# A graph network's edge pass: each read-back bucket loaded in two halves, around the edge data

### What is the reference?

```python
x = sp(atomic_embedding)                       # softplus
g = f_ij @ Wg.T                                # [400000, 64] -> [400000, 128]
u = sp(x @ Wi.T + bi)
msg = sp(x[idx_j] @ Wj.T + bj) * g
u = u + jax.ops.segment_sum(msg, idx_i, num_segments=x.shape[0])
```

### What was edited?

A bucket's load becomes two, rows 0 to 3 and rows 4 to 7 of every partition. The first half is issued between the group's row of node numbers and its attributes, the second where the whole load stood. The wait for the slot stands before the first half. VectorE waits for 32 counts per bucket instead of 16. After the chunks the two halves are issued one after the other.

```diff
-                    def load_back(n, slot):
+                    def load_back(n, slot, half):
 
-                        sp.wait_ge(back_summed, n + 1)
-                        sp.sem_inc(sync_passed, 1)
-                        sp.dma_start(back[:, slot, :, :].rearrange("p j w -> p (j w)"),
-                                     sorted_rows[bass.ds(n * ROW_CAP, ROW_CAP), :].rearrange("(p j) w -> p (j w)", j=K)
+                        if half == 0:
+                            sp.wait_ge(back_summed, n + 1)
+                            sp.sem_inc(sync_passed, 1)
+                        part = slice(half * (K // 2), (half + 1) * (K // 2))
+                        sp.dma_start(back[:, slot, part, :],
+                                     sorted_rows[bass.ds(n * ROW_CAP, ROW_CAP), :].rearrange("(p j) w -> p j w", j=K
+                                                                                             )[:, part, :]
                                      ).then_inc(back_in[slot], 16)
...
                             sp.dma_start(ends[:, g, :], rows_tab[:, 1, bass.ds(c * CE + g * GE, GE)]
                                          ).then_inc(rows_in[g], 16)
+                            k = g - (CG - BACK)
+                            if first_back is not None and k >= 0:
+                                load_back(first_back + k, k, 0)
                             sp.wait_ge(filt_made, nth_group(c, g))
                             sp.sem_inc(sync_passed, 1)
                             sp.dma_start(attr[:, g, :], ins["attr_t"][:, bass.ds(c * CE + g * GE, GE)]
                                          ).then_inc(attr_in[g], 16)
-                            if first_back is not None and g >= CG - BACK:
-                                load_back(first_back + (g - (CG - BACK)), g - (CG - BACK))
+                            if first_back is not None and k >= 0:
+                                load_back(first_back + k, k, 1)
...
                     for k in range(BACK):
-                        load_back(TAIL + k, k)
+                        load_back(TAIL + k, k, 0)
+                        load_back(TAIL + k, k, 1)
                     landed(REGIONS)
                     with sp.Fori(0, NT // BACK) as i:
                         for k in range(BACK):
-                            load_back(i * BACK + (TAIL + BACK + k), k)
+                            load_back(i * BACK + (TAIL + BACK + k), k, 0)
+                            load_back(i * BACK + (TAIL + BACK + k), k, 1)
...
                     def back_hots(n, k, loads):
-                        dve.wait_ge(back_in[k], loads * 16)
+                        dve.wait_ge(back_in[k], loads * 32)
```

### Where does the old version spend its time?

The page is one execution under the profiler, slowest core; times in us unless marked ns, Lnnn a source line. Parts: engine busy times, 40 slices in busy tenths (PEclk is TensorE's granted clock), DMA queues, the critical chain, the costliest instruction groups (busy, mean ns, idle before and its releaser), DMA issues. The chain is left out here.

```text
span 7282.9 us, 154636 instructions
## 1 busy us (share of the span) xinstructions
PE 6492.1 (89%) x40083; PEld 4710.3 (65%) x40083; DVE 5236.8 (72%) x20997; ACT 2410.3 (33%) x4537; POOL 4811.4 (66%) x4878
## 2 busy tenths in 40 slices
PE   3999999999997598999999999999999999998765
PEld 2666666666664366667777777777777777777533
DVE  8888888888887755555676766766776666766687
ACT  3555555555554422221111211112111111110154
POOL 3777777777774067777777777777777777773000
PEclk5999999999998676667998988988999989999877
DMA  5444444444444422223455454554554455546511
GB/s 176 138 130 128 133 125 136 121 135 121 135 121 127 145 85 80 81 81 114 142 147 142 136 151 143 145 142 137 148 147 142 128 151 148 149 140 189 162 56 38
DMA packets 557740, 946.02 MB, mean 130 GB/s; under 512 B 152813, under 2 KB 351722, under 8 KB 556938
## 3 DMA queue, kind: packets, MB, share of 16 engines
q1 hardware_dynamic: 378154, 574.21, 28.8%
q0 software_dynamic: 179296, 369.11, 16.3%
HBM read 576.33 MB, written 359.99 MB: 129 GB/s over the span
## 5 line engine op out<-in xcount | busy, mean ns | idle before, releaser
L1945 POOL DMA_INDIRECT sorted_rows<-p_out,p_sidx x3128 | 3106.0, 993 | 977.3 <-issue 934.2
L1200 POOL DMA_INDIRECT wgot<-y_parts,widx x1650 | 1599.8, 970 | 575.8 <-issue 501.1
L1282 PE MATMUL wdense_ps<-yb,wcounts 128*128 128x384 bf16 x8036 | 1651.6, 326 | 0.9 <-issue 0.9
L1428 ACT CAST wcounts<-wcounts_ps 128x686 bf16<-128x686 f32 x1476 | 1245.5, 844 | 901.0 <-PE wcounts_ps L1236 876.6
L1997 PE MATMUL p_back_ps<-p_back_hot,p_back 128*128 128x128 f32 x8000 | 1086.2, 294 | 38.9 <-DVE p_back_hot L2107 38.1
L2072 DVE TENSOR_SCALAR p_hot<-p_ends_ps,p_wbase 128x512 f32<-128x512 f32 x782 | 585.1, 748 | 703.9 <-PE p_ends_ps L1973 676.2
L1282 PEld LDWEIGHTS wdense_ps<-yb,wcounts 128*128 128x128 bf16 x8036 | 786.2, 98 | 458.0 <-issue 2.0
L1997 PEld LDWEIGHTS p_back_ps<-p_back_hot,p_back 128*128 128x128 f32 x8000 | 997.6, 203 | 100.8 <-DVE p_back_hot L2107 46.8
L1981 PE MATMUL p_filt_ps<-p_wg,p_attr 64*128 64x128 f32 x6256 | 1055.6, 317 | 0.3 <-DMA p_attr<-in_attr_t 0.2
L1981 PEld LDWEIGHTS p_filt_ps<-p_wg,p_attr 64*128 64x128 f32 x6256 | 888.1, 216 | 200.8 <-issue 199.1
L1990 PE MATMUL p_values_ps<-p_window,p_hot 128*128 128x128 f32 x6256 | 1016.7, 314 | 0.0
(11 more groups left out here) (241 smaller groups left out, 5972.5 us busy)
## 6 DMA issues: line engine op xcount, KB each, us to landing
p_back<-sorted_rows SPq DMA_DIRECT2D x500, 516.0 KB
p_attr<-in_attr_t SPq DMA_DIRECT2D x782, 128.0 KB
sorted_rows<-zeros SPq DMA_DIRECT2D x39, 2515.5 KB
sorted_rows<-p_out,p_sidx POOLq DMA_INDIRECT x3128
wgot<-y_parts,widx POOLq DMA_INDIRECT x1650
p_rows<-rows_tab SPq DMA_DIRECT2D x782, 2.0 KB
y_parts<-yb SPq DMA_DIRECT2D x7, 1344.0 KB, 5.7
p_window_in<-v_tab SPq DMA_DIRECT2D x131, 64.0 KB
```

Of the source, the lines that this page charges most:

```text
L1200: pool.indirect_dma_start(out=got[:, par, t, :], out_offset=None, in_=y_parts, in_offset=bass.IndirectOffsetOnAxis(ap=idx[:, par, t:t + 1] ...
L1282: m = pe.matmul(sums_ps[:, par, 0:3 * P], counts[:, at, :], yb[:, at, :, :].rearrange("p n f -> p (n f)"), start=at == 0, stop=at == 2 * Y ...
L1428: act.copy(counts[:, half * YH:(half + 1) * YH, 2 * j * SPAN:(2 * j + 2) * SPAN].rearrange("p b (t d) -> p t b d", d=SPAN), counts_ps[:, b ...
L1945: pool.indirect_dma_start(out=sorted_rows, out_offset=bass.IndirectOffsetOnAxis(ap=sidx[:, g, k:k + 1], axis=0), in_=rows[:, g, k, :], in_ ...
```

### What were the times without the change?

| | |
|---|---|
| median of 3 runs | 7305.99 us (7296.95 to 7311.92) |
| the profiled execution | 7284.81 us, span 7282.9 us |
| PE busy | 6492.1 us (89%) |
| DVE busy | 5236.8 us (72%) |
| POOL busy | 4811.4 us (66%) |
| scatter L1945 (POOL) | 3128, 3106.0 us busy, 977.3 us idle before them, 934.2 of it issue |
| bucket loads L1877 | 500 of 516.0 KB, issued from 3396.3 to 6835.9 us |

### Did it help?

The kernel needs nearly the same time, 0.25% less.

| | before | after |
|---|---|---|
| median | 7302.81 us (7291.85 to 7313.56, 14 runs) | 7283.07 us (7273.59 to 7294.9, 14 runs) |
| profiled execution | 7284.81 us | 7281.76 us |

The change makes the kernel faster by a little: the ratio is 0.9975, interval 0.9966 to 0.9983, some 20 us. The two profiled executions lie only 3 us apart, because the one of before is among its fastest, 18 us under its median of 14 runs.

A forecast was written before the change was run, and what follows sets the result against it. GpSimd's scatters were taken to bound the chunks, with TensorE's matmuls and the loads nearly level in the tail. A gain of 35 us and a cost of 15 us summed to -20 us: 7286 us, 7235 to 7335 eight times in ten.

The forecast's parts named there:

- What bounds the chunks: Chunks, from about 2600 us: they run at the pace of GpSimd's scatters, which follow each other 0.30 us apart.
- What holds scatters up: Chunks: bucket loads running beside scatters delay some, 44 ns each on average, some 110 us over about 2500 scatters.
- The gain in the chunks: Chunks: with halved packets a scatter gets past a bucket load sooner; a third of 110 us, -35 us.
- The cost after the chunks: Tail: split loads at 0.13 to 0.15 us per packet cost 5 to 35 us over 100 loads; +15 us taken.
- TensorE's part: Tail: TensorE's 8 matmuls of 275 ns are nearly level with the bucket loads.
- The slower way: Smaller packets lengthen held-up scatters, +35 us, and the tail, +25 us: 7366 us at worst, 7330 with either; slower 0.24.
- The order around the attributes: Chunks: an edge load is delayed by one wait, but edge data has 6 groups or 31 us of lead.

### Why was the prediction right in total and wrong in two terms?

The prediction was 7286 us; the median is 7283.07. It was the sum of a gain of 35 us in the chunks and a cost of 15 us in the read-backs after them. Both terms were off, and the offsets nearly cancelled: that the total came within 3 us is luck. The main cause of the measured 20 us is another than the one forecast: the halves shift VectorE's one-hots of the buckets so that they delay GpSimd's scatters less.

**What bounds the chunks: right.** It said that GpSimd's scatters, 0.30 us apart, set the pace. In every trace the chunks' time moves with the scatters' busy time while their idle time stays at 974 to 977 us: 3122.7 us busy and 4074.4 us from first to last scatter with whole loads in the chunks and halves after them, 3095.5 and 4047.2 us (2573.4 to 6620.6) with both halves issued behind the edge attributes.

**What holds scatters up: wrong.** The prediction said that bucket loads hold them up, since long scatters begin with the read-backs, and that smaller packets let them pass. The read-backs bring a second thing: VectorE's one-hot of a bucket, 1.23 us. A scatter that starts while it runs ends only 0.83 us after it, instead of 0.96 us after its own start; only those that start within 0.045 us of the one-hot's start escape. With the one-hot cut to an eighth of its elements, and all loads kept, the mean scatter fell to 961 ns (from 993 ns in the profile of before, 998 ns at the usual time), the longest from 2007 to 1161 ns, and the kernel took 7167.42 us, 133 us less, about 112 of them in the chunks. The size of what could be won, 110 us, was right; what it was put down to was not. The means and maxima that the prediction went by can't tell the two apart; a timeline around one long scatter can.

This bears on the Trainium skill, page "SBUF — State Buffer", section "Who interferes with whom", which says that a VectorE instruction with two SBUF inputs contends with a GpSimd one that reads SBUF. The trace agrees where the one-hot is ahead (up to 1.05 us of delay in a scatter, whose rows and places lie in SBUF). Where the scatter is ahead it shows no contention: a one-hot that began 0.10 us after a scatter took its usual 1.23 us, and the scatter its 0.96 us.

**The gain in the chunks: 35 us forecast, about 16 to 20 us measured.** With the halves in the chunks alone the kernel took 7281.74 us against 7298.1 us of the kernel before, a ratio of 0.9975, that of the whole change. The halves work by moving the one-hots against the starts of scatters, and win next to nothing else: with the short one-hot, halves and whole loads took 7163.8 and 7167.42 us, and 3006.1 and 3007.1 us of scatters. Of the 400 one-hots of the chunks 169 to 177 began 0.05 to 1.0 us ahead of a scatter in three traces with halves, 205 to 212 in three with loads in one issue. What the scatters under a one-hot took beyond 955 ns each is 84 to 97 us in the three with halves and 104 to 118 us in the others. With whole loads in the chunks, at the usual time, it is 115 us, and with the change 97 us: these 18 us less are what the scatters' busy time fell by (3122.7 to 3105.6 us). The 104 us are those of the profiled execution of the kernel before, which was 18 us under its median, so executions of one and the same kernel differ by this too.

**The cost after the chunks: 15 us forecast, none measured.** It was priced at 0.13 to 0.15 us per 2064-byte packet: 0.15 us, called the most, came from edge packets that shared the engines with scatters, and 0.13 us was chosen below it. Alone they take 0.108 us, close to half of the whole load's 0.21 us, so the same bytes need nearly the same share. With halves only after the chunks the ratio was 1.0003 (0.9995 to 1.0012). TensorE's part was misread too, as 8 matmuls of 275 ns, 2.2 us a bucket, which is more than the pace of 2.05 us: the trace has 16 overlapping records a bucket, 32 of them in 3.92 us, so a bucket takes 1.96 us.

**The slower way: priced a little low.** The forecast gave 7330 us if either of two losses came alone. Added to the 7306 us of the kernel before, the 25 us after the chunks make 7331 us, but the 35 us of longer scatters 7341 us. Neither came with the change.

**The order around the attributes: right that it costs little.** With both halves behind the attributes the kernel took 7270.15 us, ratio 0.9965 (0.9952 to 0.9978), at least as fast as with the attributes between them.

**Left open.** Why it takes two issues. A single issue with the same 2064-byte packets left the chunks at 4073.6 us and the kernel 0.15% slower, most of it after the chunks (219 us from last scatter to last bucket's matmul instead of 212). In the halves' traces VectorE waits for a scatter's landing more often (342 to 346 times from 3450 to 6500 us, against 281 to 313 with one issue and 301 with two loads of 64 partitions each), so its one-hots are tied more often to GpSimd's rhythm. That this shift makes the better phase is argued, not shown, and what in the second issue brings it wasn't tried. The kernel whose halves were 64 partitions each (two issues, 4128-byte packets, 7325.67 us) left the chunks at 4078.4 us, as with whole loads, but didn't settle it, because its loads were slower in themselves.

### What carries over to other kernels?

When the engine that sets the pace has a few long instructions among many equal ones, look at one of them in the timeline beside everything else that runs at its start, before naming the traffic that grew at the same time. A small gain from a reordering may be a gain of phase between two engines: take the suspected collision away in both forms of the kernel, and see whether the difference stays. Here the collision itself was worth over 100 us, five times what the change won from it.

### What did the runs show of the hardware?

- An indirect DMA issued by GpSimd, 0.96 us long by itself, ends 0.83 us (0.826 to 0.849) after a VectorE instruction with two SBUF inputs (float32, 128x1024, 1.23 us) that was running when it began, unless that one began less than 0.045 us ahead of it. One begun 0.10 us into the scatter delays neither. An instruction of 0.36 us with two SBUF inputs (float16, 128x400) delays scatters in the same way, to 1.16 us at most; of 438 scatters in the trace of before that started under a product of 0.67 us with one input in PSUM, with over 0.15 us of it to go, none took over 0.98 us.
- Loads of 2064 and 4128 bytes per packet cost the DMA engines nearly the same per byte: 0.108 us and 0.21 us a packet.
- Two loads into 64 partitions each are slower than one into all 128: 228 GB/s (22.83 MB in 100 us) at 103.0% of the DMA engines by the profile's count, against 255 GB/s (25.45 MB) at 81.8% of them. The Trainium skill, page "SBUF — State Buffer", section "Door 1: The DMA port swizzle (why `[64,N]` ≈ `[32,N]`)", says that the bandwidth depends on how many of 16 SBUF ports the partitions reach; by its table 64 adjoining partitions reach half. The trace agrees in direction, but the loss is 11%, not half.
